# Graph convolution and expert layer on one core: nodes ranked by the neighbours left after TensorE's picks, and a third PSUM buffer for picked pairs

## The chip, the cores and the metric

One Trainium2 chip, one of its NeuronCores. The metric is the device time in microseconds (us) of one execution, lower is better. The engines are TensorE (PE in the rows), VectorE (DVE), ScalarE (ACT), GpSimd (POOL) and SyncE (SP); each runs its own instructions in program order and waits on semaphores for the others.

## The reference

1250 nodes with 512 features, 41,250 edges sorted by destination (18 to 57 per node, 33 on average).

```python
def _graph_conv_max(x, src, dst, W_rel, b, W_root):
    agg = jax.ops.segment_max(x[src], dst, num_segments=N)
    agg = jnp.where(jnp.isfinite(agg), agg, 0.0)
    return agg @ W_rel.T + b + x @ W_root.T
...
h = relu(_graph_conv_max(layernorm(x), src, dst, W1_rel, b1, W1_root))
h = relu(_graph_conv_max(h, src, dst, W2_rel, b2, W2_root))
x = x + h
...
logits = layernorm(x) @ Wr                    # 8 experts
probs = softmax(logits, axis=0)
vals, idx = top_k(probs.T, 512)               # 512 nodes per expert
h = gelu(einsum('ecd,edf->ecf', x_norm[idx], W1) + b1)
out_e = einsum('ecf,efd->ecd', h, W2) + b2
x = x + zeros.at[idx].add(vals * out_e)
```

## The kernel before, in words

**Tiles of nodes.** The 1250 nodes are ranked by a key and cut into NQ = 10 tiles of 128 partitions. Tile 0 holds the 98 lightest nodes (LIGHT) and, once more, the 30 heaviest (SHADOW), whose work it shares with tile 3 (HEAVY), which holds the 128 heaviest. The ranks of the others go round so that heavy and light tiles alternate.

**Two ways to a neighbour's row.** The maximum over a node's neighbours is taken from two sources. The rows of a layer are kept in SBUF as ten chunks of 125 nodes, each in three bf16 parts (`hot`). For each node up to two neighbours are picked from every chunk, and TensorE fetches these 20 rows with one-hot matrices (`slots`): six matmuls make a pair of rows, ten pairs per tile (`pairs(k, js)`, L1161), in PSUM buffers `pp0` and `pp1` in turn. VectorE folds each pair into `acc` (`pe_pair`, L900). What the picks leave of a list is fetched from HBM by indirect DMAs that GpSimd issues (`gathers`, L845), two per pair of rows, into a ring of six pairs (`mem`); VectorE folds those into `accg` (`pool_pair`, L911; the first one in `first_three`, L917, the second and third together at L929, in tile 3 L923 and L911). A tile needs as many of these gathered pairs as the longest rest in it, rounded up to even and halved, and at least 6.

**One tile on TensorE** (`pe_tile`): pairs 0 and 1; turn the aggregate of the tile before (L1099, after `fin`) and multiply it by W_rel (L1132) in two halves around pair 2; pairs 3 and 4; turn the tile's own rows; pair 5; multiply by W_root (L1120); pairs 6 to 9; in layer 2 also the turned normalized rows and the logits of the tile before. `prow` holds three banks: `pt0` and `pt1` for turned rows and `pg` for the product; `pl` is a bank of its own for logits.

**One tile on VectorE** (`vec_tile`): `first_three`, pairs 1 to 5, a loop over the gathered pairs from the fourth on (all but two of them), pairs 6 and 7, a gathered pair, pair 8, the last gathered pair, pair 9, merge (L987 in layer 1, L985 in layer 2), then the aggregate `agg` that TensorE waits for (`fin`). The loop so has as many turns as the tile's gathered pairs less 5.

**Before the tiles**, in this order on VectorE: degrees and offsets from the sorted destinations; ranks by degree (an all-against-all comparison, L446, partly on ScalarE, L437); a record (node, offset, degree) scattered to its rank in HBM (`recd`) and read back by SyncE; the moments of the input rows; then for the ranked nodes the list of neighbours (72 indices, L560), the picks (L599 to L628), three rounds that strike picks out (L639), and the sorting of what is left (L660, L664). ScalarE and TensorE meanwhile norm and transpose, and split the rows into bf16 parts (`middle`, `low`). When VectorE has the starts of the tiles (`meta1`), ScalarE loads them into registers, one load per tile (L731), writes index columns (L741), and turns packed picks into one-hot matrices (L709, L711). GpSimd fetches the tiles' own rows (`first_rows`, `input_rows`) ahead of the first gather.

**Between the layers** the rows of layer 1 are clamped (L934), scattered to HBM (L861), and read again in chunks.

Of the kernel before, what the change touches and what calls it, by code (L numbers as in the profile page):

```python
# [76 lines left out]
def build(nc, x, src, dst, w1_rel, b1, w1_root, w2_rel, b2, w2_root, wr, fw1, fb1, fw2, fb2, out):  # L77
    with ExitStack() as ctx:
# [166 lines left out]
        ph, po = ([pp[i][:, u, :] for u in range(2)] for i in range(2))  # L245
        pl = ps("pl", [P, 512])
# [4 lines left out]
            li gr xt xte hb ge ob oe du dg dd dy xo bp wy""".split()  # L251
# [106 lines left out]
        for lo, hi in PARTS:  # L358
            s.dma_start(big_x[lo:hi, HQ:NQ, :], xc[lo:hi, HQ:NQ, :]).then_inc(S["x"], 16)
# [45 lines left out]
        cv.link(v.tensor_scalar(key[:, :], deg[:, :], 0.0, 8191.0, ALU.max, ALU.min))  # L405
        cv.link(v.scalar_tensor_tensor(key[:, :], key[:, :], 2048.0, node[:, :], ALU.mult, ALU.add))
# [8 lines left out]
        def row_on_all(col, diagf):  # L415

            after(t, cv, cv.do(spread(col, diagf)))
            return [ct.do(t.matmul(prow[:, i:i + 512], ones[:, :], diagf[:, i:i + 512], start=True, stop=True))
                    if i + 512 <= NS else
                    ct.do(t.matmul(prow[:, i:NS], ones[:, :], diagf[:, i:NS], start=True, stop=True))  # L420
                    for i in range(0, NS, 512)]

        for i, n in enumerate(row_on_all(key[:, :], diag)):
            after(a, ct, n)
            hi = min(512 * i + 512, NS)
            n_row = ca.do(a.activation(keyrow[:, 512 * i:hi], prow[:, 512 * i:hi], ACT.Copy))

        cv.do(v.tensor_copy(rec[:, :, 0], node[:, :]))
        cv.do(v.tensor_copy(rec[:, :, 1], off[:, 0:NQ]))
        cv.do(v.tensor_copy(rec[:, :, 2], deg[:, :]))  # L430
        cv.do(v.tensor_copy(rec[:, :, 3], deg[:, :]))

        after(a, ca, n_row)
        by_act = [q for q in range(NQ) if q % 5 in (1, 3)]
        n_act = {}
        for q in by_act:
            n_act[q] = ca.link(a.activation(junk_a[:, :], keyrow[:, 0:N], ACT.Sign, bias=key[:, q:q + 1], scale=-1.0,  # L437
                                          accum_out=rank[:, q:q + 1]))
# [17 lines left out]
        for q in range(NQ):  # L456
            n = cv.do(v.bn_stats(st[0:CN, q, :], big_x[0:CN, q, :]))
# [24 lines left out]
        for q in range(NQ):  # L482
            s.wait_ge(s_run[q], 16)
# [1184 lines left out]
```

## Time and profile before

| | us |
|---|---|
| median of 3 runs (937.76 to 938.67) | 938.34 |
| the profiled execution: its own time | 937.75 |
| its span in the trace | 935.9 |
| TensorE busy / weight loads | 701.5 / 319.2 |
| VectorE busy | 679.0 |
| GpSimd busy | 552.9 |
| ScalarE busy | 270.0 |

Busy time alone names no bound here: TensorE and VectorE are both busy for about three quarters of the span and hand work to each other in every tile. The stages have to be read one by one. Starts are in us from the span's start; a row's bracket says how long its engine was idle before it and what ended that.

### The profile page before, as it was taken

Reading aid. Unit: us, or ns where it says so; the run is one execution under the profiler, and the core shown is the slowest. Engines: PE = TensorE matmul, PEld = TensorE weight load, DVE = VectorE, ACT = ScalarE, POOL = GpSimd, SP = SyncE. Lnnn points to the kernel's source line nnn. Section 1 sums busy time; section 2 is a strip of 40 time slices with the busy share of each in tenths; the row PEclk is TensorE's granted clock in tenths of the full one; section 3 lists DMA queues with packets and bytes.
Section 4 is the critical chain, followed back from the end, with each engine's and each line's share of the span. In section 5 each row is a group of like instructions: output and inputs, shape, how many; then the busy total and the mean of one; then the engine's idle time right before and its main releaser. Section 6 shows DMA issues by size and latency. Waiting matters only on the chain.

```text
span 935.9 us, 9704 instructions
## 1 busy us (share of the span) xinstructions
PE 701.5 (75%) x2541; PEld 319.2 (34%) x2541; DVE 679.0 (73%) x1233; ACT 270.0 (29%) x389; POOL 552.9 (59%) x537
## 2 busy tenths in 40 slices
PE   0218658885888788773698948887887697899996
PEld 0105223332333333321243424343433353354442
DVE  3679957888788888845898878888898697832110
ACT  0356260222221222203344314431442132022222
POOL 5554265767777776766566677667565000766644
PEclk9858879998899999977999979998999899999999
DMA  5816265666777675669566777677665300686746
GB/s 137 251 12 198 83 213 174 205 207 175 219 217 212 201 215 166 200 205 252 155 186 211 223 206 240 210 227 238 201 177 161 102 1 1 210 237 106 142 73 85
DMA packets 64770, 162.18 MB, mean 173 GB/s; under 512 B 16383, under 2 KB 20755, under 8 KB 64709
## 3 DMA queue, kind: packets, MB, share of 16 engines
q0 software_dynamic: 40448, 124.74, 48.0%
q1 hardware_dynamic: 17004, 17.16, 6.5%
q10 hardware_dynamic: 7272, 19.74, 6.3%
q8 instruction: 20, 0.33, 0.2%
q14 instruction: 26, 0.21, 0.1%
HBM read 143.37 MB, written 18.11 MB: 173 GB/s over the span
## 4 chain that ended last, share of the span: by engine, by line
DVE 35%; PE 31%; issue 15%; DMA 9%; POOL 4%; DVEq 2%; ACT 1%; POOLq 0%; SPq 0%; ACTq 0%
PE pp L1161 9%; DVE acc L900 8%; DMA mem<-tab,ic 7%; DVE weights L911 7%; PE prow L1132 5%; PE pp L1559 5%; PE pp L1572 5%; PE prow L1099 3%; PE prow L1120 2%; POOL mem L845 2%; DVE mem L1399 2%; DVE mem L615 1%; PE pp L1342 1%; DVE acc L985 1%; DVE mem L607 1%
## 5 line engine op out<-in xcount | busy, mean ns | idle before, releaser
L845 POOL DMA_INDIRECT mem<-tab,ic x372 | 395.7, 1064 | 187.6 <-issue 110.7
L1161 PE MATMUL pp<-weights,slots 128*128 128x512 bf16 x1200 | 302.8, 401 | 105.1 <-DVE acc L900 81.2
L900 DVE TENSOR_TENSOR acc<-acc,pp 128x1024 f32<-128x1024 f32 x180 | 219.3, 1218 | 26.5 <-PE pp L1161 19.1
L1161 PEld LDWEIGHTS pp<-weights,slots 128*128 128x128 bf16 x1200 | 116.3, 102 | 292.1 <-DVE acc L900 105.0
L911 DVE TENSOR_TENSOR weights<-weights,mem 128x1024 f32<-128x1024 f32 x128 | 157.0, 1226 | 17.2 <-DVE weights L911 11.7
L1132 PE MATMUL prow<-weights,aggT 128*128 128x512 f32 x160 | 80.9, 632 | 13.7 <-ACT aggT L1209 13.7
L1120 PE MATMUL prow<-weights,rootT 128*128 128x512 f32 x160 | 74.0, 605 | 0.0
L1611 POOL DMA_INDIRECT out<-mem,node_of x28 | 44.1, 1574 | 41.7 <-ACT mem L1589 35.3
L1600 POOL DMA_INDIRECT mem<-xnd,slot_of x20 | 21.6, 1078 | 77.1 <-DVE weight_of L1534 71.3
L1540 DVE COPY weights<-prow 128x512 f32<-128x512 f32 x28 | 18.0, 686 | 67.1 <-PE prow L1099 67.1
L1209 ACT ACTIVATE aggT<-prow 128x512 f32<-128x512 f32 x20 | 11.9, 597 | 166.8 <-PE prow L1099 166.8
L1559 PE MATMUL pp<-weights 128*128 128x512 f32 x112 | 49.3, 593 | 0.9 <-DVE weights L1540 0.9
L1572 PE MATMUL pp<-weights,mem 128*128 128x512 f32 x112 | 49.3, 593 | 0.8 <-ACT mem L1580 0.8
L711 ACT ACTIVATE slots<-slots,ones 128x2560 bf16<-128x2560 bf16 x20 | 48.6, 2430 | 0.7
L709 ACT ACTIVATE slots<-slots,npcol 128x2560 bf16<-128x2560 bf16 x20 | 48.4, 2421 | 0.5 <-ACT weights L741 0.4
L1132 PEld LDWEIGHTS prow<-weights,aggT 128*128 128x128 f32 x160 | 30.2, 199 | 43.3 <-issue 22.1
L1204 ACT ACTIVATE rootT<-prow 128x512 f32<-128x512 f32 x20 | 12.0, 598 | 114.2 <-PE prow L1099 114.2
L929 DVE TENSOR_TENSOR weights<-mem 128x1024 f32 x18 | 22.1, 1225 | 25.5 <-SPq L810 23.5
L1120 PEld LDWEIGHTS prow<-weights,rootT 128*128 128x128 f32 x160 | 28.7, 189 | 33.2 <-issue 33.2
L917 DVE TENSOR_TENSOR acc<-mem,pp 128x1024 f32<-128x1024 f32 x20 | 24.4, 1221 | 18.4 <-PE pp L1161 7.4
L503 PE MATMUL pp<-ident,weights 128*128 128x128 f32 x64 | 11.2, 358 | 29.8 <-ACT weights L505 21.8
L1589 ACT ACTIVATE mem<-pp,weight_of 128x512 f32<-128x512 f32 x28 | 19.3, 688 | 45.9 <-PE pp L1572 45.9
(349 smaller groups left out, 820.6 us busy)
## 6 DMA issues: line engine op xcount, KB each, us to landing
slots<-ttd ACTq DMA_DIRECT2D x20, 640.0 KB, 5.7
mem<-tab,ic POOLq DMA_INDIRECT x372, 3.7
weights<-in_L_ffn_W SPq DMA_DIRECT2D x9, 512.0 KB, 6.1
weights<-in_L_ffn_W ACTq DMA_DIRECT2D x7, 512.0 KB, 4.2
xnd<-xin ACTq DMA_DIRECT2D x10, 256.0 KB, 3.1
mem<-in_x SPq DMA_DIRECT2D x2, 1120.0 KB
tab<-mem SPq DMA_DIRECT2D x1, 2240.0 KB
weights<-in_L_gnn_W_rel SPq DMA_DIRECT2D x2, 1024.0 KB, 12.2
```

The costliest lines, as they stand in the source:

```text
L709: a.activation(sel[u], sel[u], ACT.Abs, bias=npcol[:, :]).then_inc(s_hot[u], 1)
L711: a.activation(sel[u], sel[u], ACT.Relu, bias=ones[:, 0:1], scale=-1.0).then_inc(s_hot[u], 1)
L845: g.indirect_dma_start(ring[:, h * PAIR + k, :], None, tables[l], bass.IndirectOffsetOnAxis(ic[:, j * PAIR + k:j * PAIR + k + 1], 0))\
L900: v.tensor_tensor(acc[:, :, :], acc[:, :, :], pp[j % 2][:, :, :], ALU.max).then_inc(S["pa"], 1)
L911: v.tensor_tensor(accg, accg, in_ring(slot), ALU.max).then_inc(S["done"], 1)
L1099: ins = t.transpose(dst_bank[:, c * P:c * P + P], in_[:, c * P:c * P + P], ident[:, :])
L1120: t.matmul(pg, rootT[:, c, :], wroot[l][:, c, :], start=False, stop=False)
L1132: ins = t.matmul(pg, aggT[:, c, :], wrel[l][:, c, :], start=False, stop=c == C - 1)
L1161: ins = t.matmul(pp[j % 2][:, i, :], sel[u][:, j * KP + i, :], hot[:, j, w, :], start=w == 0, stop=w == 2)
L1559: ins = t.matmul(pp[0][:, f, :], w1s[:, i + 1, c, f * P:f * P + P], rowsT[i % 2][:, c, :], start=c == 0, stop=c == C - 1)
L1572: ins = t.matmul(pp[1][:, b % 2, :], hidden[i % 2][:, f, b * P:b * P + P], w2s[:, i + 1, f, :], start=f == 0, stop=f == FC - 1)
L1611: g.indirect_dma_start(out, bass.IndirectOffsetOnAxis(node_of[:, i + 1, b:b + 1], 0), own_row[i % 2 * 4 + b], None, compute_op=ALU.add).th ...
```

## The change

1. **Ranking.** Lists of neighbours are now read and picked from for the nodes in their given order, and the key of the ranking is what the picks leave of a list (`nvalid`), no longer the degree. The record carries all of it: node, count left, fallback, 20 picks, and the 64 places of the list with the picks struck out (87 floats, where it had 4). After it is read back only the split of the 30 heaviest nodes is left: their rest is divided between tile 3 and tile 0 at source row 875, no longer by position.
2. **PSUM.** The banks of `pt0` and `pt1` become a third buffer for picked pairs; the buffers are used in turn over all tiles. All turned rows and the logits share the bank `pl`, with new waits on their evacuation. TensorE now waits for the pair two before instead of one before.
3. **Start of layer 1.** The one-hot matrices of tile 0 are made in two halves with an event each; index columns of tiles 0 and 1 come first; the splitting (`low`, `middle`) is spread differently; the second and third gathered pair of tile 0 are taken after pair 2.
4. **End of layer 1.** The last tile is clamped straight from PSUM (`clamp_last`), and ScalarE's copy of it waits for that.

With the reference's input the numbers of gathered pairs, worked out from the graph on paper by the two keys, are, for tiles 0 to 9: before 6, 8, 10, 14, 8, 9, 11, 7, 9, 11, in total 93; now 8, 7, 9, 13, 6, 8, 11, 6, 8, 10, in total 86. Both layers use the same lists.

```diff
-        cv.link(v.tensor_scalar(key[:, :], deg[:, :], 0.0, 8191.0, ALU.max, ALU.min))
+        n = cv.do(v.tensor_copy(starti[:, :], off[:, 0:NQ]))
+        after(g, cv, n)
+        for q in range(NQ):
+            g.indirect_dma_start(runs[:, q, :], None, srcp,
+                                 bass.IndirectOffsetOnAxis(starti[:, q:q + 1], 1)).then_inc(s_run[q], 16)
...
+        cv.link(v.tensor_tensor(nvalid[:, :], deg[:, :], nvalid[:, :], ALU.subtract))
+        cv.link(v.tensor_scalar(key[:, :], nvalid[:, :], 0.0, 8191.0, ALU.max, ALU.min))
...
+        cv.do(v.tensor_copy(rec[:, :, 1], nvalid[:, :]))
+        cv.do(v.scalar_tensor_tensor(rec[:, :, 3:3 + TC], tsub[:, :, :], -float(CN), tval[:, :, :], ALU.add, ALU.mult))
...
-        v.wait_ge(S["recs"], 96)
+        v.wait_ge(S["recs"], 80)
+        cv.do(v.tensor_copy(scnt[:, :], recs[:, :, 1]))
+        cv.link(v.tensor_copy(node[:, :], recs[:, :, 0]))
...
+        upto, past = rest_of[:, HEAVY, :], rest_of[:, 0, :]
+        cv.do(v.scalar_tensor_tensor(upto, upto, upper[:, :], upto, ALU.is_le, ALU.mult))
+        n = cv.link(v.scalar_tensor_tensor(past, past, lower[:, :], past, ALU.is_gt, ALU.mult))
...
+        buffers = [pp[0][:, :, :], pp[1][:, :, :], prow[:, 0:1024].rearrange("p (u d) -> p u d", u=2)]
...
-                v.tensor_tensor(acc[:, :, :], acc[:, :, :], pp[j % 2][:, :, :], ALU.max).then_inc(S["pa"], 1)
+                v.tensor_tensor(acc[:, :, :], acc[:, :, :], buffers[(k * PAIRS + j) % 3], ALU.max).then_inc(S["pa"], 1)
...
                 t.wait_ge(S["fin"], k + 1)
-                four(pt1, agg, "aT")
+                if k == NQ - 1:
+                    t.wait_ge(S["rTe"], NQ + 1)
+                if k > NQ:
+                    t.wait_ge(S["lge"], k - NQ)
+                four(pl[:, :], agg, "aT")
...
-                    if j > 1 or k:
-                        t.wait_ge(S["pa"], k * PAIRS + (j - 1))
+                    if j > 2 or k:
+                        t.wait_ge(S["pa"], k * PAIRS + (j - 2))
...
+            def clamp_last(q):
+                v.wait_ge(S["gn"], q + 1)
+                v.tensor_scalar(stage[:, q, :], pg, 0.0, TOP, ALU.max, ALU.min).then_inc(S["hc"], 1)
```

What the change moves, at three places. First VectorE right after the degrees, before (the names: `deg` degrees, `rec` the record, `mem` scratch space):

```order
L402 TENSOR_TENSOR deg<-pl,off 128x10 [waits c_vec,c_pe]
L405 TENSOR_SCALAR key<-deg 128x10 [waits c_vec]
L406 SCALAR_TENSOR_TENSOR key<-key,node 128x10 [waits c_vec]
L411 TENSOR_TENSOR mem<-ident,key 128x1280 [waits c_vec]
L428 CAST rec<-node 128x10
L429 CAST rec<-off 128x10
```

and VectorE around the ranking now, far behind it:

```order
L518 TENSOR_TENSOR nvalid<-deg,nvalid 128x10 [waits c_vec]
L519 TENSOR_SCALAR key<-nvalid 128x10 [waits c_vec]
L520 SCALAR_TENSOR_TENSOR key<-key,node 128x10 [waits c_vec]
L423 TENSOR_TENSOR mem<-ident,key 128x1280 [waits c_vec]
L527 COPY mem<-node 128x10
L528 COPY mem<-nvalid 128x10
L529 TENSOR_SCALAR mem<-fbk 128x10
L530 SCALAR_TENSOR_TENSOR mem<-mem 128x10x20
L536 MATCH_REPLACE mem<-mem 128x64 x10
L536 MATCH_REPLACE mem<-mem 128x64 [waits c_vec] x20
L554 TENSOR_SCALAR mem,rank<-mem,key 128x1250 [waits c_vec,c_act]
```

The ranking has moved behind the picks and behind the thirty instructions that strike them out.

Second ScalarE between the packed picks and the first one-hot matrix. Before (ten register loads L731, two index columns, one matrix):

```order
L531 ACTIVATE weights<-prow 125x512 [waits c_pe] x2
L692 ACTIVATE mem<-pp 100x256 [waits c_pe]
L696 DMA ttd<-mem 100x128 [waits c_act]
L696 DMA ttd<-mem 100x128
L703 DMA slots<-ttd 128x2560 [waits s_bits]
L731 TENSOR_LOAD meta [waits c_vec]
```

and now, where `weights<-prow` are the evacuations of `low` and `middle`, and the load L753 after them stands eight times in a row:

```order
L747 ACTIVATE weights<-weights,fb_,good 128x56
L717 DMA slots<-ttd 128x1280 [waits s_bits,c_act]
L717 DMA slots<-ttd 128x1280
L593 ACTIVATE weights<-prow 125x512 [waits c_pe]
L585 ACTIVATE weights<-prow 125x512 [waits c_pe]
L593 ACTIVATE weights<-prow 125x512 [waits c_pe]
L585 ACTIVATE weights<-prow 125x512 [waits c_pe]
L593 ACTIVATE weights<-prow 125x512 [waits c_pe] x2
L753 TENSOR_LOAD meta
L753 ISA x2
```

Six evacuations and eight loads now stand between the transfer of the picks and the instruction that makes a matrix of them, where ten loads and two index columns stood.

Third TensorE at the start of tile 0 now; `pp0`, `pp1` and `prow` are the three buffers, and `pl` takes the turned rows:

```order
L1217 MATMUL pp0<-weights,slots0 128x512 x5
L1217 MATMUL pp1<-weights,slots0 128x512 x6
L1217 MATMUL prow<-weights,slots0 128x512 x6
L1217 MATMUL pp0<-weights,slots0 128x512 [waits s_pa]
L1217 MATMUL pp0<-weights,slots0 128x512 x5
L1217 MATMUL pp1<-weights,slots0 128x512 [waits s_pa]
L1217 MATMUL pp1<-weights,slots0 128x512 x5
L1149 MATMUL pl<-ident,mem 128x128 [waits s_xs]
```

The first wait for VectorE (`s_pa`) stands before the fourth pair, where it stood before the third; the order of TensorE's work inside a tile is as before.

## Rows read from the trace of the kernel before

**Rows 1.** Stages: length, busy PE PEld DVE ACT POOL, clock, DMA share, GB/s.

```profile
0.00:125.00 125.00, 45.12 (x160) 27.08 (x160) 90.45 (x486) 48.01 (x76) 57.78 (x80) 0.80 0.49 142
125.00:407.00 282.00, 229.00 (x843) 95.46 (x844) 230.50 (x204) 68.32 (x58) 202.46 (x191) 0.95 0.67 200
...
431.00:732.00 301.00, 235.91 (x925) 105.48 (x923) 259.12 (x282) 103.39 (x175) 194.65 (x187) 0.94 0.67 203
```

**Rows 2.** The page's costliest groups: the gathers, busy, mean ns, idle before.

```profile
L845 POOL DMA_INDIRECT mem<-tab,ic x372 | 395.7, 1064 | 187.6 <-issue 110.7
```

**Rows 3.** VectorE in order of time, layer 1: start, length, line.

```profile
151.51 1.23 DVE L987 TENSOR_TENSOR acc<-acc,weights 128x1024 f32<-128x1024 f32 x1
...
267.16 1.22 DVE L987 TENSOR_TENSOR acc<-acc,weights 128x1024 f32<-128x1024 f32 x1
...
276.83 2.54 DVE L900 TENSOR_TENSOR acc<-acc,pp 128x1024 f32<-128x1024 f32 x2 [1.68 <-PE pp L1161]
...
282.40 1.23 DVE L911 TENSOR_TENSOR weights<-weights,mem 128x1024 f32<-128x1024 f32 x1 [0.19 <-DVE weights L911]
283.81 1.23 DVE L911 TENSOR_TENSOR weights<-weights,mem 128x1024 f32<-128x1024 f32 x1 [0.19 <-DVE weights L911]
...
293.63 1.23 DVE L987 TENSOR_TENSOR acc<-acc,weights 128x1024 f32<-128x1024 f32 x1
...
404.85 1.23 DVE L987 TENSOR_TENSOR acc<-acc,weights 128x1024 f32<-128x1024 f32 x1
```

**Rows 4.** TensorE in order of time, tile 5 of layer 1.

```profile
269.16 0.66 PE L1099 MATMUL prow<-ident,agg 128*128 128x128 f32 x4 [0.63 <-DVE agg L992]
...
283.61 2.75 PE L1161 MATMUL pp<-weights,slots 128*128 128x512 bf16 x12
```

**Rows 5.** VectorE's first turn after the heavy tile, and its wait.

```profile
247.71 1.23 DVE L929 TENSOR_TENSOR weights<-mem 128x1024 f32 x1 [2.87 <-SPq L810]
```

**Rows 6.** VectorE in order of time, the merges of layer 2.

```profile
460.75 1.23 DVE L985 SCALAR_TENSOR_TENSOR acc<-weights,acc 128x1024 f32<-128x1024 f32 x1
...
584.71 1.23 DVE L985 SCALAR_TENSOR_TENSOR acc<-weights,acc 128x1024 f32<-128x1024 f32 x1 [0.15 <-DVE acc L900]
...
612.47 1.23 DVE L985 SCALAR_TENSOR_TENSOR acc<-weights,acc 128x1024 f32<-128x1024 f32 x1
...
729.23 1.23 DVE L985 SCALAR_TENSOR_TENSOR acc<-weights,acc 128x1024 f32<-128x1024 f32 x1
```

**Rows 7.** VectorE before the tiles, in order of time.

```profile
38.25 1.51 DVE L446 TENSOR_SCALAR_CACHE_REDUCE mem<-mem,key 128x1250 f32<-128x1250 f32 x1 [4.84 <-ACT mem L426]
...
48.37 6.03 DVE L457 BATCH_NORM_STATS2 xnT<-mem 125x6 f32<-125x512 f32 x10
...
58.84 0.15 DVE L541 CAST k<-k0i 128x1 f32<-128x1 int32 x1 [0.76 <-DMA k0i<-recd]
...
68.67 0.53 DVE L599 SCALAR_TENSOR_TENSOR mem<-mem 128x360 f32<-128x360 int32 x1 [4.52 <-DMA mem<-srcp,starti]
...
95.46 0.09 DVE L639 MATCH_VALUE_LOAD LT<-mem 128x8 f32 x1
...
95.67 0.08 DVE L639 MATCH_VALUE_LOAD LT<-mem 128x8 f32 x1
```

**Rows 8.** ScalarE in order of time, the first index columns.

```profile
118.72 1.00 ACT L741 ACTIVATE weights<-weights,fb_,good 128x56 f32 x2 [7.99 <-DVE LT L664]
```

**Rows 9.** GpSimd in order of time, the first gathers of layer 1.

```profile
121.84 0.94 POOL L845 DMA_INDIRECT mem<-tab,ic  x1 [5.17 <-DMA ic<-weights]
123.09 0.95 POOL L845 DMA_INDIRECT mem<-tab,ic  x1 [0.30 <-issue]
```

**Rows 10.** TensorE in order of time, the first picked pairs of layer 1.

```profile
125.10 6.56 PE L1161 MATMUL pp<-weights,slots 128*128 128x512 bf16 x18 [15.28 <-ACT slots L711]
```

**Rows 11.** TensorE in order of time, after the last tile of layer 1.

```profile
408.66 6.09 PE L1132 MATMUL prow<-weights,aggT 128*128 128x512 f32 x8 [0.69 <-ACT aggT L1209]
```

**Rows 12.** GpSimd in order of time, the last scatter of layer 1.

```profile
416.29 1.00 POOL L861 DMA_INDIRECT tab<-weights,nodeo  x1 [0.53 <-DVE weights L934]
```

More of the change, by code:

```diff
@@ L54 @@
 FIRST = 2
+EARLY, LATE = range(0, NC // 2), range(NC // 2, NC)
 DOWN = 5
@@ L417, in row_on_all @@
             after(t, cv, cv.do(spread(col, diagf)))
[L418 to L438, printed above, removed]
@@ L454, in build @@
-        v.wait_ge(S["x"], 64)
+            return [ct.do(t.matmul(bank[:, 0:min(512, NS - i)], ones[:, :], diagf[:, i:min(i + 512, NS)],
+                                   start=True, stop=True))
+                    for i, bank in zip(range(0, NS, 512), (ph[0], ph[1], po[0]))]
+        cv.do(v.memset(half3[:, :], 1.5))
+        cv.link(v.tensor_scalar(k0s[:, :], shm[:, :], 2.0, -1.0, ALU.mult, ALU.add))
+        cv.do(v.tensor_scalar(lower[:, :], shm[:, :], float(SHARED), None, ALU.mult))
+        cv.do(v.tensor_scalar(upper[:, :], shm[:, :], float(SHARED - LIMIT), float(LIMIT), ALU.mult, ALU.add))
@@ L505, in build @@
                 evs.append(ca.do(a.activation(wt[:, k, :], b[:, :], ACT.Copy)))
+        for lo, hi in ((0, HQ), (HQ, NQ)):
+            for q in range(lo, hi):
+                v.wait_ge(s_run[q], 16)
+            if lo == 0:
+                after(v, cv, cv.n)
+            n = cv.do(v.scalar_tensor_tensor(lists[:, lo:hi, :], runs[:, lo:hi, 0:LW], 1.0, within[:, lo:hi, 0:LW],
+                                             ALU.add, ALU.mult))
+            n_max, n_below = {NC + 1: n, NC: n}, {NC - 1: n}
+            for c in range(NC - 1, -1, -1):
+                if c:
+                    after(v, cv, n_max[c + 1])
+                    if c == NC - 1:
+                        after(v, cv, n)
+                    n_below[c - 1] = cv.do(v.scalar_tensor_tensor(
+                        below[c % 2][:, lo:hi, :], lists[:, lo:hi, :], float(CN * c), lists[:, lo:hi, :],
+                        ALU.is_le, ALU.mult))
+                after(v, cv, n_below[c])
+                if c == 0:
+                    after(v, cv, cv.n)
+                m = lists if c == NC - 1 else below[(c + 1) % 2]
+                for q in range(lo, hi):
+                    n_max[c] = cv.do(v.max(out=tops[:, q, c, :], in_=m[:, q, 0:MAXR]))
@@ L633, in build @@
-        low(NC - 3)
-        middle(NC - 1)
-        for i in range(3):
-            for q in range(NQ):
-                if i:
-                    after(v, cv, n - NQ + 1 + q)
-                m = cv.do(v.match_replace(out=rest_of[:, q, :], in_to_replace=taken[:, q, 8 * i:8 * i + 8],
-                                          in_values=rest_of[:, q, :] if i else lists[:, q, :], imm_value=0.0))
-            n = m
-        n_taken = n
+        cv.do(v.tensor_copy(nodef[:, :], node[:, :]))
+        cv.link(v.tensor_copy(nodeo[:, :], node[:, :]))
@@ L697, in build @@
                 .then_inc(S["bits"], 16)
-        after(g, ca, n_low[NC - 1])
-        first_rows(range(0, HQ))
         def selectors(q):
```

303 lines of the change are left out of this document (166 added, 137 removed).

## The prediction

> **What bounds the kernel now.** I read the stages first, then VectorE in order of time inside them, then the engine that ends VectorE's waits. The stages [rows 1] show four parts: 125 us before the tiles, 282 us of layer 1, 301 us of layer 2, and behind them a part that the change leaves alone. In the tile stages VectorE is busy 230.5 of 282 and 259.1 of 301 us, TensorE 229.0 and 235.9. That names no winner, so I go into one tile.
>
> Merges cut VectorE's order into tiles. Tile 5 of layer 1 (9 gathered pairs, so 4 loop turns) lasts 293.63 − 267.16 = 26.47 us [rows 3]. Inside it the loop turns follow each other every 1.41 us (282.40 to 283.81), and the only real wait is 1.68 us for picked pair 3 [rows 3], which TensorE makes after turning and multiplying the aggregate; that order is not changed. So such a tile is a sum of VectorE's own work, and one gathered pair more or less is one turn: **T(p) = 26.47 + 1.41 (p − 9)**.
>
> It has a floor, TensorE's. The aggregate is turned at 269.16, 2.0 after the merge; pairs 6 and 7 are made in the two halves of the 2.75 us from 283.61 [rows 4], so pair 6 is there at 285.0, 15.8 after the turn. Behind pair 6 VectorE still has four picked and two gathered pairs, 6 × 1.2 = 7.2. The floor is 2.0 + 15.8 + 7.2 = **25.0 us**: below 8 gathered pairs fewer gathers bring nothing.
>
> In layer 2 tile 5 lasts 612.47 − 584.71 = 27.76 [rows 6]; T(p) = 27.76 + 1.41 (p − 9). TensorE has two more small jobs there (turned normalized rows, logits); I put its floor at 25.9, an estimate.
>
> What the rule leaves out is waiting for gathers at the heavy tile. GpSimd needs 1.25 us per gather (121.84 to 123.09, [rows 9]), so 2.5 per pair against VectorE's 1.41 in the loop, and the ring holds six pairs; long loops drain it, and the turn after the heavy tile waits 2.87 us for a gather [rows 5]. By the rule tiles 1 to 9 of layer 1 sum to 248.0 (8, 10, 14, 8, 9, 11, 7, 9, 11 pairs); from merge to merge they take 404.85 − 151.51 = 253.3 [rows 3]. So 5.3 are extra waits. In layer 2: rule 259.3, measured 729.23 − 460.75 = 268.5 [rows 6], extra 9.2.
>
> **The change, part by part.**
>
> *Fewer gathers in tiles 1 to 9.* Now 7, 9, 13, 6, 8, 11, 6, 8, 10. The rule with its floor gives 25.0 + 26.47 + 32.11 + 25.0 + 25.06 + 29.29 + 25.0 + 25.06 + 27.88 = 240.9, so −7.1. In all 28 of 372 gathers go [rows 2]; tiles 1 to 9 lose 9 pairs per layer, 18 gathers or 22.5 us of GpSimd's time, five of the pairs by the end of tile 4. That should take most of the extra waits: I take 4.2 of 5.3. If none go it is −7.1, if all go −12.4. **Layer 1: −11.3.** Layer 2: 251.3 by the rule, −8.0, and 5.2 of 9.2 extra waits (none −8.0, all −17.2). **Layer 2: −13.1** with rounding.
>
> *Tile 0 gets two pairs more* (6 to 8). In layer 2 GpSimd works ahead of it during the change of layers and it is VectorE's: 2 × 1.41 = **+2.8**. In layer 1 it belongs to the start.
>
> *The third buffer.* VectorE does not wait for picked pairs except for pair 3, whose place in TensorE's program stays, and TensorE's waits for VectorE lie in the shadow of the 7.2 us above. It can give back what a late VectorE costs TensorE; I take it at nothing on its own, since the floor of 25.0 is a chain that passes through no buffer. The sharing of one bank by turned rows and logits adds waits on evacuations that ScalarE makes at once; ScalarE is busy 68 of 282 us [rows 1]. Cover: TensorE is behind VectorE there anyway in tiles over 8 pairs; without it each costs about an evacuation, 0.5 us. The Trainium skill ("TensorE: Matmul & The Clock Gate", section "HAM oscillation — how this bites in real kernels") reports a kernel in which double-buffering PSUM gave no further gain, 126.6 to 125.5 us; by it the sum stays as it is, and the rows above say so by themselves.
>
> *The change of layers.* The clamp from PSUM saves a copy, about 0.5, in a chain whose 6.09 us product [rows 11] stays. GpSimd idled only 0.53 before the last scatter [rows 12], so the gain is bounded by it, plus up to half a microsecond of shorter waits: **−1.0** (between 0 and −1.3).
>
> *Before the tiles.* The ranking moves behind the picks. VectorE's first comparison stands at 38.25 after a wait of 4.84 for the row of keys [rows 7], so what precedes it ends at 33.4. From there the moments now follow at once (6.0, row at 48.37), with some small operations and the fetch of the lists: 44.5. The lists' work took 68.67 to 95.46, 26.8: now 71.3. Key and spread 1.5: 72.8. VectorE fills the record and strikes out the picks (one per 0.21, 95.46 to 95.67; thirty take 6.3): 79.8. That covers the row of keys, 4.84 again. Ranks, scatter and reading back took 38.25 to 58.84, 20.6: now **100.4**. The records are 22 times longer. A page of the Trainium skill ("DMA: Bandwidth & Descriptors", section "Specifications") puts transfers under 512 bytes below line rate; 16 and 348 bytes are both below, no row shows how the length bears on it, and the sum takes the measured 20.6. Bounds of that step: 20.6, and 20.6 + 6 if each of the ten scatters takes as long to issue as a gather with 2 KB rows and lands later.
>
> From the strikes' end (95.46 + 6.3 = 101.8) to the first matmul of picked pairs (125.10, [rows 10]) were 23.3 us. From 100.4 plus 1.5 for the split it would be 125.2. On top: six evacuations and eight loads on ScalarE in front of the first one-hot matrix. Before, ten loads lay in the 7.99 us ahead of 118.72 [rows 8], in the shadow of VectorE's sorting (L664). Now they follow `low(9)`, which VectorE's sorting does not cover, and `n_starts` waits for counts behind TensorE work of this stage, whose mean granted clock is 0.80 [rows 1]. Half a matrix instead of a whole one gives 2.4 back. I take +3.3 (bounds −3 and +9): first matmul at **128.5**.
>
> GpSimd's `first_rows(0..4)` now come after `low(9)`: five at 1.25, so the first gather starts at about 128 and not 121.84 [rows 9]. Tile 0 needs 8 pairs: 128 + 8 × 2.5 = 148, 2.5 to land, and 4.7 for the last gathered pair, pair 9 and what stands between: merge at 155.2, before 151.51: **+3.7** (−2 to +9).
>
> **Sum:** +3.7 − 11.3 − 1.0 + 2.8 − 13.1 = **−18.9**, from 937.75 to 918.9 for the profiled execution. The median of the runs was 938.34, 0.6 above it, so 919.5.
>
> **Rivals.**
>
> *All waits go.* If the third buffer and fewer gathers together remove every extra wait: −12.4 and −17.2, and the sum is −24.1; with the start at its good end −26 to −28: about **912**. For it: the waits are for gathers [rows 5]. Against: at 13 pairs the loop has 8 turns at 1.41 against 2.5 per pair, still faster than GpSimd.
>
> *No extra waits go,* or the shared bank eats what goes: −7.1 − 8.0 instead of −11.3 − 13.1 is 9.3 less: **928.8**. For it: tile 3 is still the heaviest by far. With half of them gone 924.
>
> *The start is dearer.* ScalarE's chain (loads, evacuations, one-hot) and `first_rows` behind it at +9: **925**.
>
> *The other side: slower.* One mechanism: the chain key, row, ranks, scatter, read back, split, starts, one-hot now follows the picks, and nothing of the tiles can start before it. The tiles win 22.6 in my sum (11.3 + 1.0 + 13.1 − 2.8). It decides from there: if the first merge comes later than 151.5 + 22.6 = 174, the kernel is slower. A landing of the long records at some 20 us instead of the few it was would do it: about **941**. Against: the ten scatters are spread over the comparisons and carry 435 KB in all; the stage ran at 142 GB/s [rows 1], at which that is 3 us.
>
> *The ranking doesn't thin the lists as worked out* (counts as before): only +3.7 and −1.0 stay, **941**. The counts are from the graph, so this is remote.
>
> **Chances.** The sum as forecast, within some 4 us: 0.45; all waits go 0.15; part or none of the waits go 0.2; dearer start 0.15; slower 0.03; the rest, both small changes cancelling, 0.02. A difference within 0.2% (1.9 us) can hardly be told from none. The range reaches from 910 (all waits go, good start) to 927 (dearer start, or few waits go); faster by over 0.2%: 0.95, the same 0.02, slower 0.03.
>
> **What would show it.** The first comparison of ranks at about 80, the split at about 100, the first matmul of picked pairs near 128.5, the first gather near 128, tile 0's merge near 155. Tile 5 of layer 1 (8 pairs) at 25.1 from merge to merge and tile 7 (6 pairs) at 25.0, not 22.2: if light tiles fall below 25, the floor is wrong. From first to last merge 242.0 in layer 1 and 255.4 in layer 2. Waits for gathers after tile 3 smaller than 2.87. The forecast fails most easily at the start, whose terms are moved chains rather than rows, and at the extra waits, of which I only chose a share.

## The result, and the profile after

The changed kernel takes 946.02 us (median of 12 runs, 938.73 to 949.06) against 937.89 (12 runs, 936.06 to 940.8): ratio **1.007, 95% interval 1.0044 to 1.0095**. It is slower by 8 us where 19 us less were forecast. Its times also spread more: 10 us from lowest to highest against 5.

The profiled execution took 944.79 us, its span is 942.9. Below, "answers to [rows n]" means the same view as that group of rows, taken from the changed kernel. The stages after, cut at the same places of the program (length, busy PE, PEld, DVE, ACT, POOL, granted clock, DMA share, GB/s; the mark x counts records, and an fp32 matmul leaves two; answers to [rows 1]):

```profile
0.00:134.00 134.00, 54.03 (x171) 29.76 (x172) 89.08 (x482) 49.86 (x81) 58.80 (x81) 0.86 0.48 137
134.00:416.00 282.00, 229.57 (x832) 98.94 (x830) 221.40 (x197) 66.67 (x54) 181.62 (x176) 0.92 0.63 189
...
440.00:740.00 300.00, 243.00 (x932) 111.73 (x931) 253.66 (x292) 104.28 (x177) 177.99 (x173) 0.91 0.65 196
```

VectorE and GpSimd do less, 9 and 21 us in layer 1, and the layer is not shorter. TensorE's busy time has not fallen, and its granted clock has gone from 0.95 and 0.94 to 0.92 and 0.91. The gathers fell as said (row of the page, answers to [rows 2]):

```profile
L883 POOL DMA_INDIRECT mem<-tab,ic x344 | 358.4, 1042 | 216.3 <-issue 117.0
```

The merges of VectorE that bound the layers, first and last of each (answer to [rows 3, 6]):

```profile
156.69 1.22 DVE L1035 TENSOR_TENSOR acc<-acc,weights 128x1024 f32<-128x1024 f32 x1
...
414.24 1.23 DVE L1035 TENSOR_TENSOR acc<-acc,weights 128x1024 f32<-128x1024 f32 x1
...
472.80 1.23 DVE L1033 SCALAR_TENSOR_TENSOR acc<-weights,acc 128x1024 f32<-128x1024 f32 x1
...
734.52 1.23 DVE L1033 SCALAR_TENSOR_TENSOR acc<-weights,acc 128x1024 f32<-128x1024 f32 x1
```

| us | before | forecast | after | after less forecast |
|---|---|---|---|---|
| first merge | 151.5 | 155.2 | 156.7 | +1.5 |
| layer 1, first to last merge | 253.3 | 242.0 | 257.6 | +15.5 |
| change of layers, to the next merge | 55.9 | 57.7 | 58.6 | +0.9 |
| layer 2, first to last merge | 268.5 | 255.4 | 261.7 | +6.3 |
| from there to the end | 206.7 | 206.7 | 208.4 | +1.7 |

The miss is in layer 1. TensorE in order of time in the changed kernel, at the start of tile 7 (start, length; in brackets the idle before and what ended it; answers to [rows 4]):

```profile
332.35 0.78 PE L1149 MATMUL pl<-ident,agg 128*128 128x128 f32 x4 [2.90 <-DVE agg L1040]
333.81 3.78 PE L1186 MATMUL prow<-weights,aggT 128*128 128x512 f32 x4 [0.69 <-ACT aggT L1265]
337.38 2.54 PE L1217 MATMUL pp<-weights,slots 128*128 128x512 bf16 x6
339.76 1.88 PE L1186 MATMUL prow<-weights,aggT 128*128 128x512 f32 x4
```

The first half of the W_rel product (L1186, two fp32 matmuls, so x4) takes 3.78 us, the second, as many, 1.88; pair 2 between them takes 2.54 and not 1.46. Before, the first half took 1.98 in every tile of layer 1 and in all but one of layer 2; now six of nine in layer 1 take 3.2 to 3.8, and four of nine in layer 2. The stretches of one such tile (277.52 is its product), same columns as the stages:

```profile
270.00:273.30 3.30, 3.30 (x16) 1.35 (x14) 3.30 (x4) 0.00 (x0) 1.49 (x2) 1.00 0.46 189
...
277.50:280.70 3.20, 3.18 (x5) 1.20 (x6) 2.56 (x3) 0.00 (x0) 0.00 (x0) 0.60 0.24 72
280.70:282.30 1.60, 1.60 (x7) 0.68 (x5) 0.14 (x1) 0.00 (x0) 1.07 (x2) 0.74 0.00 0
282.30:284.30 2.00, 2.00 (x7) 0.81 (x7) 1.22 (x1) 0.05 (x1) 1.70 (x2) 1.00 0.70 172
```

The granted clock is 1.00 (2.4 GHz) up to the idle, 0.60 and 0.74 behind it, and then 1.00 again: the first of these stretches lies mostly, the second about half at the lower level of 1.2 GHz. VectorE's waits for picked pairs in tile 7 of layer 1:

```profile
339.96 1.22 DVE L938 TENSOR_TENSOR acc<-acc,pp 128x1024 f32<-128x1024 f32 x1 [2.59 <-PE pp L1217]
342.98 1.22 DVE L938 TENSOR_TENSOR acc<-acc,pp 128x1024 f32<-128x1024 f32 x1 [1.79 <-PE pp L1217]
...
351.25 1.22 DVE L938 TENSOR_TENSOR acc<-acc,pp 128x1024 f32<-128x1024 f32 x1 [2.89 <-PE pp L1217]
```

The same tile in the run `fill10_l1` (described below), where its product runs at the high clock:

```profile
330.23 1.22 DVE L939 TENSOR_TENSOR acc<-acc,pp 128x1024 f32<-128x1024 f32 x1 [1.68 <-PE pp L1221]
...
338.50 1.22 DVE L939 TENSOR_TENSOR acc<-acc,pp 128x1024 f32<-128x1024 f32 x1 [2.89 <-PE pp L1221]
```

So the first wait, 2.59 us, is the one that the slow product adds; the 2.89 us are there at either clock, and belong to the floor of a tile of 6 pairs. The tile has 6 gathered pairs instead of 7 and lasts 358.51 − 330.34 = 28.17 us, where it lasted 348.41 − 322.94 = 25.47 before and lasts 25.21 in `fill10_l1`.

What comes ahead is one idle of 2.8 to 2.9 us before the aggregate's turn. Before, it was 0.63 there [rows 4], behind two others of 0.89 and 0.72 (TensorE in the kernel before, pairs 0 and 1 of tile 5, and the product after the turn):

```profile
264.89 1.46 PE L1161 MATMUL pp<-weights,slots 128*128 128x512 bf16 x6 [0.89 <-DVE acc L900]
267.07 1.47 PE L1161 MATMUL pp<-weights,slots 128*128 128x512 bf16 x6 [0.72 <-DVE acc L900]
...
270.50 1.98 PE L1132 MATMUL prow<-weights,aggT 128*128 128x512 f32 x4 [0.69 <-ACT aggT L1209]
```

TensorE waited for VectorE before pair 0, before pair 1 and before the turn. With a third buffer both pairs are made ahead of time, and what is left of the waiting comes in one piece, and right in front of the product that VectorE's pair 3 is waiting for. The kernel before has an idle longer than that in the tiles of layer 1, but elsewhere. Here in tile 6 of layer 1, TensorE and then the granted clock of its stretches:

```profile
316.94 5.75 PE L1161 MATMUL pp<-weights,slots 128*128 128x512 bf16 x18 [4.10 <-DVE acc L900]
```

```profile
316.90:319.00 2.10, 2.06 (x8) 0.79 (x9) 2.01 (x2) 0.00 (x0) 1.79 (x2) 0.75 0.67 168
319.00:321.00 2.00, 2.00 (x6) 0.73 (x5) 2.00 (x3) 0.00 (x0) 1.39 (x3) 0.50 0.74 214
321.00:323.00 2.00, 1.84 (x8) 0.66 (x7) 1.85 (x3) 0.00 (x0) 1.70 (x2) 0.91 0.77 184
```

Its clock falls too, to 0.50, but on pairs 8, 9 and 0, which at 1.9 us each still keep up with VectorE, and it is back at the product.

### The profile page after: what moved, and what is told of

It is laid out like the page before. It is cut to its first block, busy times and chain, and to the rows that moved or that the text cites. A ratio compares the mean times of both kernels' runs of the same rounds, so it can differ in the third digit from the quotient of the medians.

```text
span 942.9 us, 9527 instructions
## 1 busy us (share of the span) xinstructions
PE 717.4 (76%) x2541; PEld 331.4 (35%) x2541; DVE 660.1 (70%) x1215; ACT 270.1 (29%) x391; POOL 517.2 (55%) x509
## 4 chain that ended last, share of the span: by engine, by line
PE 34%; DVE 30%; issue 18%; POOL 7%; DMA 7%; DVEq 2%; ACT 2%; POOLq 0%; SPq 0%; ACTq 0%
PE prow L1186 8%; DVE acc L938 7%; PE pp L1217 5%; PE pp L1617 5%; DVE weights L949 5%; PE pp L1630 5%; DMA mem<-tab,ic 4%; PE prow L1170 3%; PE prow L1217 3%; POOL mem L883 2%; PE pl L1149 2%; DVE mem L1457 2%; DVE mem L507 1%; DVE acc L1033 1%; PE prow L1149 1%
## 5 line engine op out<-in xcount | busy, mean ns | idle before, releaser
L883 POOL DMA_INDIRECT mem<-tab,ic x344 | 358.4, 1042 | 216.3 <-issue 117.0
L1217 PE MATMUL pp<-weights,slots 128*128 128x512 bf16 x804 | 205.4, 401 | 52.9 <-DVE acc L938 25.3
L938 DVE TENSOR_TENSOR acc<-acc,pp 128x1024 f32<-128x1024 f32 x120 | 146.1, 1218 | 35.1 <-PE pp L1217 30.8
L949 DVE TENSOR_TENSOR weights<-weights,mem 128x1024 f32<-128x1024 f32 x114 | 139.9, 1227 | 12.5 <-DVE weights L949 9.4
L1217 PEld LDWEIGHTS pp<-weights,slots 128*128 128x128 bf16 x804 | 80.9, 103 | 175.7 <-issue 65.5
L1186 PE MATMUL prow<-weights,aggT 128*128 128x512 f32 x160 | 96.1, 734 | 13.7 <-ACT aggT L1265 13.7
L1217 PE MATMUL prow<-weights,slots 128*128 128x512 bf16 x396 | 101.3, 394 | 4.3 <-DVE weights L992 2.8
L938 DVE TENSOR_TENSOR acc<-acc,prow 128x1024 f32<-128x1024 f32 x60 | 73.0, 1217 | 14.9 <-PE prow L1217 12.5
L1217 PEld LDWEIGHTS prow<-weights,slots 128*128 128x128 bf16 x396 | 39.8, 101 | 61.8 <-issue 22.1
L1149 PE MATMUL pl<-ident,agg 128*128 128x128 f32 x80 | 16.0, 332 | 48.4 <-DVE agg L1040 31.5
L1186 PEld LDWEIGHTS prow<-weights,aggT 128*128 128x128 f32 x160 | 34.1, 225 | 49.1 <-issue 27.1
```

The costliest lines, as they stand in the source:

```text
L883: g.indirect_dma_start(ring[:, h * PAIR + k, :], None, tables[l], bass.IndirectOffsetOnAxis(ic[:, j * PAIR + k:j * PAIR + k + 1], 0))\
L938: v.tensor_tensor(acc[:, :, :], acc[:, :, :], buffers[(k * PAIRS + j) % 3], ALU.max).then_inc(S["pa"], 1)
L949: v.tensor_tensor(accg, accg, in_ring(slot), ALU.max).then_inc(S["done"], 1)
L1149: ins = t.transpose(dst_bank[:, c * P:c * P + P], in_[:, c * P:c * P + P], ident[:, :])
L1186: ins = t.matmul(pg, aggT[:, c, :], wrel[l][:, c, :], start=False, stop=c == C - 1)
L1217: ins = t.matmul(buffers[(k * PAIRS + j) % 3][:, i, :], sel[u][:, j * KP + i, :], hot[:, j, w, :], start=w == 0, stop=w == 2)
```

## The experiments

Two theories at first. *Clock*: the third buffer gathers TensorE's idle into one stretch ahead of the product, and the clock falls on the critical path. *Rivals*: the shared bank's waits cost the time; or the lighter tiles do it, whatever the buffers.

**Waits for the pair one before** (`one_before`), buffers, bank and ranking as changed:

```diff
-                    if j > 2 or k:
-                        t.wait_ge(S["pa"], k * PAIRS + (j - 2))
+                    if j > 1 or k:
+                        t.wait_ge(S["pa"], k * PAIRS + (j - 1))
```

> The changed kernel, but TensorE waits for the pair one before, as before the change, instead of two before; the third buffer, the shared bank and the ranking stay. Theory (clock): running ahead gathers TensorE's idle time into one stretch of 2.8 us ahead of the aggregate's turn, and the granted clock falls, so the first half of the W_rel product takes 3.2 to 3.8 us instead of 1.98. Then this kernel shows three short idles (0.9, 0.7, 0.6), the half product at 1.98 in all tiles, layer 1 at 243 us from first to last merge (now 257.6), layer 2 at 256 (now 261.7), and 918 to 925 us in all. Rival (bank): the waits of the shared bank for turned rows cost the time; then nothing changes, 942 to 948. Rival (light tiles): with fewer gathers TensorE waits less often but longer whatever the buffers; then at most 5 us are gained, 938 to 944.

930.39 us, ratio 0.9929 (0.9901 to 0.9956). TensorE in the same tile as the stretches above:

```profile
267.45 1.46 PE L1217 MATMUL prow<-weights,slots 128*128 128x512 bf16 x6 [0.89 <-DVE acc L938]
269.63 1.47 PE L1217 MATMUL pp<-weights,slots 128*128 128x512 bf16 x6 [0.72 <-DVE acc L938]
271.73 0.66 PE L1149 MATMUL pl<-ident,agg 128*128 128x128 f32 x4 [0.63 <-DVE agg L1040]
273.07 1.98 PE L1186 MATMUL prow<-weights,aggT 128*128 128x512 f32 x4 [0.69 <-ACT aggT L1265]
```

Three short idles and 1.98 again, in all nine tiles of layer 1 (layer 2: in eight of nine). Layer 1 is 243.7 us long, layer 2 259.2. A stricter wait makes the kernel 15.6 us faster. The bank is still shared, so it is not the bank; the lists are as light, so it is not these alone. The time is 5 us above the range expected: in the profiled execution (927.92 us) layer 2 is 3.2 us longer than the 256 expected and the first merge comes 2.0 us later than in the changed kernel, and the median lies another 2.5 us higher.

**Filling the idle** (`fill8`): eight matmuls without use in front of the wait for the aggregate.

```diff
-                t.wait_ge(S["fin"], k + 1)
...
+                if k % NQ != NQ - 1:
+                    for w in range(FILL):
+                        t.matmul(pl[:, :], sel[(k + 1) % 2][:, 0, :], hot[:, 0, 0, :], start=True, stop=True)
+                t.wait_ge(S["fin"], k + 1)
```

> The changed kernel with eight bf16 matmuls (128x512) more per tile, into the shared bank just before TensorE waits for the aggregate; their result is overwritten. 18 x 8 matmuls more, 1.7 us of work per tile at the high clock. Theory (clock): the idle of 2.8 us becomes about 1.1, the clock stays, the half product takes 1.98 us: 918 to 928 us although there is more work. Rivals (bank, light tiles): more work on TensorE cannot make it faster: 944 to 955.

932.65 us, 0.9949 (0.9924 to 0.9975): 144 matmuls more and 13 us less, but 5 us above the range expected. The idle ahead of the turn is now 1.0 to 1.2 us in layer 1, and still four of nine first halves in layer 1 take 3.1 to 3.7 us; layer 1 is 249.3 long, layer 2 260.7. In layer 2 the fillers hold up the turn in the tiles of 6 pairs (28.0 us instead of 25.9 for tile 7).

**Ten fillers, in layer 1 alone** (`fill10_l1`), FILL = 10 and `if k < NQ - 1`:

> The changed kernel with ten filling matmuls ahead of the aggregate's turn in layer 1 alone. With eight in both layers the idle there was 1.07 us and four of nine half products of layer 1 were still slow; in layer 2 fillers held up the turn in tiles of 6 pairs. Theory (clock): idle about 0.6 us now, at most two slow half products in layer 1, layer 1 at 243 to 246 us from first to last merge (257.6 in the changed kernel), layer 2 as in the changed kernel (262): 928 to 934 us. If the length of this idle does not matter, layer 1 stays at 249 or more.

932.05 us, 0.993 (0.9901 to 0.9958). TensorE at the same place:

```profile
265.12 2.32 PE L1181 MATMUL pl<-weights,slots 128*128 128x512 bf16 x10
268.08 0.66 PE L1150 MATMUL pl<-ident,agg 128*128 128x128 f32 x4 [0.64 <-DVE agg L1041]
269.42 1.98 PE L1190 MATMUL prow<-weights,aggT 128*128 128x512 f32 x4 [0.69 <-ACT aggT L1269]
```

All nine products of layer 1 are at the high clock, and layer 1 takes 242.5 us, between these merges:

```profile
156.24 1.23 DVE L1036 TENSOR_TENSOR acc<-acc,weights 128x1024 f32<-128x1024 f32 x1
...
398.78 1.23 DVE L1036 TENSOR_TENSOR acc<-acc,weights 128x1024 f32<-128x1024 f32 x1
```

257.6 − 242.5 = 15.1 us are what the clock costs in layer 1, at unchanged buffers, waits and lists. The tiles say it one by one: the six whose product was slow in the changed kernel are now 1.7 to 3.0 us shorter (2.9, 3.0, 1.7, 1.7, 3.0 and 2.7, which is all of it), the three others are as long as before to 0.02 us. Layer 2 is left as changed, and is 260.6 with slow products in it.

**The third buffer alone, on the kernel before** (`before_third`): buffers in turn, turned rows and logits in `pl`, the wait for the pair two before.

```diff
-                v.tensor_tensor(acc[:, :, :], acc[:, :, :], pp[j % 2][:, :, :], ALU.max).then_inc(S["pa"], 1)
+                v.tensor_tensor(acc[:, :, :], acc[:, :, :], buffers[(k * PAIRS + j) % 3], ALU.max).then_inc(S["pa"], 1)
...
-                four(pt1, agg, "aT")
+                four(pl[:, :], agg, "aT")
...
-                    if j > 1 or k:
-                        t.wait_ge(S["pa"], k * PAIRS + (j - 1))
+                    if j > 2 or k:
+                        t.wait_ge(S["pa"], k * PAIRS + (j - 2))
```

> The kernel before with the third PSUM buffer alone: turned rows and logits in the shared bank, TensorE waits for the pair two before. Ranking and start as before, 93 gathered pairs. Theory (clock): the third buffer by itself makes the kernel slower, since the idle of 2.8 us ahead of the aggregate's turn appears here too. The run with the degree key after the change has nearly this tile stage; less its later first merge (155.8 against 151.5) it says 969.7 - 4.3, less the pair more of tile 0 in both layers: 960 to 966 us, half products at over 3 us in most tiles. Rival (the buffer is harmless, the new start or the lighter tiles do it): 936 to 940.

959.87 us, 1.0221 (1.019 to 1.0253): **the buffer, with the shared bank and the wait that come with it, costs some 20 us** on its own, just under the range expected. TensorE in its first tile, and the clock of the product:

```profile
153.71 0.66 PE L1100 MATMUL pl<-ident,agg 128*128 128x128 f32 x4 [2.80 <-DVE agg L993]
155.05 2.96 PE L1137 MATMUL prow<-weights,aggT 128*128 128x512 f32 x4 [0.69 <-ACT aggT L1214]
```

```profile
155.50:158.00 2.50, 2.50 (x5) 0.83 (x4) 1.86 (x2) 0.00 (x0) 0.00 (x0) 0.58 0.12 37
```

The lists are the old ones, so the rival of the light tiles falls as well. All first halves of layer 1 take 2.9 us or more here.

**Ranking by degree again**, with each of three orders of TensorE. The edit:

```diff
-        cv.link(v.tensor_scalar(key[:, :], nvalid[:, :], 0.0, 8191.0, ALU.max, ALU.min))
+        cv.link(v.tensor_scalar(key[:, :], deg[:, :], 0.0, 8191.0, ALU.max, ALU.min))
```

> The changed kernel with the ranking by degree again (one operand); the order of the start, the third buffer and the bank stay. Gathered pairs by tile are then 7, 8, 10, 14, 8, 9, 11, 7, 9, 11, in all 94 instead of 86. Theory (clock): the third buffer costs here as well, the longer loops come on top: the rule gives +7 in layer 1 and +7 in layer 2: 952 to 960, half products at over 3 us in most tiles. Rival (light tiles): the heavier lists bring back the short waits and the high clock: 936 to 944, no slower than with the new ranking.

> Waits for the pair one before, as in the run of 930.4 us, but ranked by degree (94 pairs). The price of the ranking where the clock stays up and TensorE does not run ahead: by the rule +7 and +8 in the layers, less 1.4 twice in tile 0, plus some waits for gathers, so 944 to 950 us, 14 to 20 above 930.4. With the waits of the change the ranking was worth 23.6; if it is worth as much here, the clock has no part in that difference.

> Pair 2 ahead of the aggregate as in the fastest run so far (907.1), but ranked by degree (94 gathered pairs, tiles 7, 8, 10, 14, 8, 9, 11, 7, 9, 11). It says what the ranking is worth where the clock stays up. If VectorE's own work decides (1.41 us a turn, floor 23.9 in layer 1): +7 in layer 1, +8 in layer 2, less 1 in tile 0, so 921 us. Rival: the lists are worth as much as with the order of the change, 23.6 us (969.7 less 946.0): 931 or more.

| us, and ratio to the kernel before | by what is left | by degree | worth |
|---|---|---|---|
| waits two before (the change) | 946.0, 1.007 | 969.7, 1.0346 (1.0323 to 1.0369) | 23.6 |
| waits one before | 930.4, 0.9929 | 945.7, 1.0087 (1.0064 to 1.0111) | 15.3 |
| two before, pair 2 first (below) | 907.1, 0.9672 | 928.9, 0.9914 (0.9882 to 0.9946) | 21.8 |

The ranking is worth 15 to 24 us, depending on TensorE's order. With waits one before, 15.3 lies in the expected 14 to 20; the layers grow by 9.1 and 9.3 us where the rule says 7 and 8, and a start that is 1.1 us earlier gives some back. With waits two before I expected 952 to 960 us, and 969.7 is 10 above it: by degree all nine first halves of layer 1 are slow (3.3 to 3.8 us) and not six, and five of nine in layer 2 and not four, so part of the 23.6 is the clock again. The rival stated for the changed order fell clearly: heavy lists do not bring the clock back.

That the ranking is worth 21.8 and not 14 with pair 2 first I had wrong too: layer 2 by degree is 264.2 long and not the 259.6 expected, layer 1 241.4 and not 239.1. All nine products of both layers run at 3.70 us there, so it is not the clock. The heavy tile 3, with one pair more, alone takes 2.8 and 3.1 us more instead of the rule's 1.4; the rest of the difference stays open.

**Pair 2 ahead of the aggregate** (`two_first`): the third buffer is free for pair 2 at the merge, 2 us before the aggregate.

```diff
-                pairs(k, (0, 1))
+                pairs(k, (0, 1, 2))
                 if q:
                     neighbours(k - 1)
                     neighbours_product(k - 1, (0, 1))
-                pairs(k, (2,))
```

> The changed kernel, but picked pair 2 of a tile is made before the turn and product of the aggregate (pairs 0, 1, 2, then both halves of the product, then pairs 3 and 4). The third buffer is free for it as soon as pair 9 of the tile before is folded, at the merge, 2 us before the aggregate. Theory (clock): the stretch of 2.8 us is cut by 1.3 us of useful work into two idles under 1 us; the half product takes 1.98 us, and VectorE's wait for pair 3 (1.68) shrinks: 905 to 920 us. Rival (bank): unchanged waits, 940 to 946. If the clock falls all the same, as the idle before the merge is now the long one, 935 to 944.

**907.13 us, 0.9672 (0.9646 to 0.9698)**, the times within 3 us of each other. TensorE again at the turn:

```profile
261.58 1.47 PE L1217 MATMUL pp<-weights,slots 128*128 128x512 bf16 x6 [0.70 <-DVE acc L938]
263.68 0.66 PE L1149 MATMUL pl<-ident,agg 128*128 128x128 f32 x4 [0.63 <-DVE agg L1040]
265.03 3.70 PE L1186 MATMUL prow<-weights,aggT 128*128 128x512 f32 x8 [0.69 <-ACT aggT L1264]
```

VectorE waits 0.39 us where it waited 1.68 for pair 3 [rows 3]:

```profile
270.06 1.22 DVE L938 TENSOR_TENSOR acc<-acc,prow 128x1024 f32<-128x1024 f32 x1 [0.39 <-PE prow L1217]
```

The whole product takes 3.70 us for its four fp32 matmuls (x8) in all nine tiles of layer 1, and the idle is in two pieces under 1 us with useful work between. In layer 2 two of nine products still take 5.40 us. The tiles of 6 to 8 pairs now last 23.9 us, under the floor of 25.0, since 1.3 us of work have left the stretch from the turn to pair 6. Layer 1 is 232.1 us long, layer 2 251.6. It is 23 us less than with waits one before, where the order of the change is 16 more. In layer 1, where both have the high clock, seven of nine tiles are shorter by the 1.3 us that VectorE no longer waits for pair 3. That it takes the third buffer to get there is argued and not shown: pair 2 first was not run with waits one before, where pair 2 would have to wait for VectorE to fold pair 0 of the same tile.

**Two more steps on it.** `root_early` turns the tile's own rows between pairs 1 and 2, and has ScalarE copy them out before the aggregate; `ends_filled` puts eight fp32 matmuls ahead of the last turn of each layer, where TensorE idles 5 to 6 us; `ends_root_early` is both.

```diff
-                t.wait_ge(S["fin"], k + 1)
...
+                if k % NQ == NQ - 1:
+                    for w in range(8):
+                        t.matmul(pl[:, :], ident[:, :], wrel[l][:, 0, :], start=True, stop=True)
+                t.wait_ge(S["fin"], k + 1)
...
                 pairs(k, (0, 1))
                 if q:
+                    root(k)
+                pairs(k, (2,))
+                if q:
                     neighbours(k - 1)
                     neighbours_product(k - 1, (0, 1))
-                pairs(k, (2,))
```

> Pair 2 ahead of the aggregate, and the turn of the tile's own rows (0.6 us) moved as well, between pairs 1 and 2, into TensorE's idle before the merge; ScalarE copies them out before the aggregate. If TensorE's sum is the floor of the light tiles, their waits for pair 7 (0.8 to 2.6 us in tiles of 6 and 7 pairs) shrink by 0.6 each, some six tiles: 903 to 905 us. Rival: the added copy in the shared bank delays the aggregate's turn in all tiles: 908 to 915.

> Pair 2 ahead of the aggregate (907.1), and eight filling fp32 matmuls into the shared bank ahead of the last aggregate's turn of each layer, where TensorE idles 6 and 5 us and the product then runs at the low clock (5.87 us in layer 1 against 3.70). Theory (clock): both products take 3.7 us. In layer 2 nothing else bounds the chain, 2 us gained; in layer 1 GpSimd's scatters are nearly as late, at most 1: 904 to 906 us. Rival: the matmuls themselves delay the turn: 907 to 910.

> The same fillers on the kernel with the early turn of the own rows (906.1): by the same sums 903 to 905 us, if the two edits add up; the early turn alone could not be told from none.

906.09 (0.9651, 0.9623 to 0.9678), 912.08 (0.9718, 0.9676 to 0.9759) and 905.85 us (0.9656, 0.9635 to 0.9678). The early turn shortens layer 1 by 2.7 us (232.1 to 229.4), but the first merge and the change of layers come 1.1 us later each, and it can't be told from 907.1. All three times are above what was expected (903 to 905, 904 to 906 and 903 to 905). The fillers at the ends bring the clock back there and gain no time. TensorE at the end of layer 1, with fillers:

```profile
385.54 7.13 PE L1180 MATMUL pl<-weights,ident 128*128 128x512 f32 x16 [0.69 <-ACT rootT L1262]
392.51 0.60 PE L1149 MATMUL pl<-ident,agg 128*128 128x128 f32 x4
393.79 3.70 PE L1189 MATMUL prow<-weights,aggT 128*128 128x512 f32 x8 [0.69 <-ACT aggT L1267]
```

and without:

```profile
389.90 1.11 PE L1149 MATMUL pl<-ident,agg 128*128 128x128 f32 x4 [6.05 <-DVE agg L1040]
391.70 5.87 PE L1186 MATMUL prow<-weights,aggT 128*128 128x512 f32 x8 [0.69 <-ACT aggT L1264]
```

The product takes 3.70 instead of 5.87, but starts 2.1 later. Of that 1.0 comes from a later first merge, the rest from the fillers, which last 7.13 us where the idle was 6.05: they were sized too long. Of the 7 us by which the profiled span of `ends_filled` (911.7) exceeds that of `two_first` (904.9), 1.0 stand at the first merge, 1.6 in the change of layers, 2.2 in layer 2 and the rest behind it; why the places that the edit does not touch are slower stays open.

## Why the prediction was wrong, point by point

**Start.** Right, nearly step by step, as VectorE's first comparison, its first work on what was read back (after a wait of 9.85 us for it), TensorE's first pairs and GpSimd's first gather show (answers to [rows 7, 9, 10]):

```profile
79.05 1.52 DVE L554 TENSOR_SCALAR_CACHE_REDUCE mem<-mem,key 128x1250 f32<-128x1250 f32 x1
...
98.95 0.17 DVE L603 COPY scnt<-LT 128x10 f32<-128x10 f32 x1 [9.85 <-DMA LT<-recd]
```

```profile
129.45 5.30 PE L1217 MATMUL pp<-weights,slots 128*128 128x512 bf16 x12 [7.19 <-ACT slots L725]
```

```profile
129.43 0.95 POOL L883 DMA_INDIRECT mem<-tab,ic  x1 [0.30 <-issue]
```

79.8, 100.4, 128.5 and 128 were forecast; the merge came at 156.7 (155.2). The chain of records was read back 19.9 us after its first comparison (20.6 with the short records): 348 bytes cost nothing over 16.

**Fewer gathers in layer 1.** The rule (26.47 us at 9 pairs, 1.41 for each more or less, floor 25.0) holds where the clock does: `fill10_l1` has 25.17 (7), 26.47 (9), 33.02 (13), 25.17 (6), 25.18 (8), 29.30 (11), 25.21 (6), 25.17 (8), 27.85 (10), 242.5 in all against 242.0. The wait for a gather behind the heavy tile, which was to shrink from 2.87 us, is 1.44 there, but 2.09 in the changed kernel and 3.19 in `one_before`.

**The third buffer: the step that failed.** "I take it at nothing on its own": measured alone, with its wait and the shared bank, it costs 20 us, and in the changed kernel 15.6 against waits one before. I looked at what the waits hide in time, found the floor to be a chain without a buffer in it, and did not ask where TensorE's idle would go once it ran ahead, and at which clock the product would then run. The rows for it were there: short idles of 0.89, 0.72 and 0.63 us ahead of a product of 1.98, a granted clock of 0.50 after an idle of 4.10 in the kernel before itself, and in [rows 11] a product of 6.09 us at the end of layer 1, of which I wrote only that it stays. It is the same product that takes 3.70 at the high clock, and ahead of its turn TensorE was idle for 2.98 us:

```profile
406.86 1.12 PE L1099 MATMUL prow<-ident,agg 128*128 128x128 f32 x4 [2.98 <-DVE agg L992]
```

The prediction's sentence on the Trainium skill ("TensorE: Matmul & The Clock Gate", section "HAM oscillation — how this bites in real kernels") took from that page only that double-buffering PSUM gained nothing. That is one kernel's result and no rule: here the third buffer costs, 1.0221, with one order and is part of a gain, 0.9672, with another. The same section says that a TensorE which waits for a DMA between groups of matmuls comes back at the slow clock; here the waiting is for VectorE, and the trace agrees in six of nine tiles of layer 1.

**Layer 2.** The extra waits did not go as chosen: with the clock up (`one_before`) it is 259.2 long and not 255.4. I had 5.2 of 9.2 us going; 259.2 − 251.3 = 7.9 are left, so 1.3 go. Of the 7.9, 2.4 stand in the heavy tile 3, and 1.7 in tile 8, whose product is slow even in `one_before`. The changed kernel is another 2.5 longer (261.7 − 259.2) and has four slow products instead of one; as its waits differ too, how much of the 2.5 is the clock is not separated.

**Change of layers and end.** 58.6 against 57.7; this was not taken apart. The last product of layer 2 ran mostly at the low clock, 5.31 us where 3.70 is the fast one and was seen before. That fits the 1.7 at the end but is not shown to be it: in `one_before` this product takes 5.88 us, and from the last merge to the end there are 206.3 us, less than before.

Together: clock in layer 1 15.1, rest of layer 1 0.4, layer 2 6.3, start 1.5, change of layers 0.9, end 1.7: the 25.9 us between forecast and measured span. None of the rivals had the mechanism. The one for "slower" put it at the start, which cost 5.2 us in all, and the one in which the shared bank eats the gain fell with `fill10_l1`, which shares the bank and has the forecast length of layer 1. One sum was off as well: all waits gone with the start at −2 is −29.8 and not −26 to −28, so this rival reached down to 908.5.

Open: which idle lowers the clock is not settled. The same 2.80 us ahead of the turn went with a product of 3.22 us in tile 5 and of 1.98 in tile 6 of layer 1, and with eight fillers the first half was slow behind four idles of 1.02 to 1.07 us and fast behind five of 1.07 to 1.17, while three idles of 0.6 to 0.9 us with work between them were harmless in layer 1. No run here separates the length of an idle from its place in time.

## What to carry to other kernels

Before giving an engine with a clock that falls when idle more room to run ahead, ask where its idle will be afterwards: waits that were spread between pieces of work may come together in front of the one piece that others wait for. Look also at what is to be moved into the room that a buffer gives: the same third buffer cost 20 us alone and, with one pair put ahead of the wait, was part of a gain of 31. And price the parts of a change apart: the ranking was worth 15 to 24 us with every order tried and could not be seen in the total.

## What the runs showed of the hardware that was not expected

Work without use in front of a wait made the kernel faster: eight matmuls per tile, 13 us less. At times the granted clock was low behind an idle of about 1 us: with eight fillers the product behind an idle of 1.07 us ran at a granted clock of 0.63:

```profile
272.90:276.00 3.10, 3.07 (x5) 1.13 (x6) 2.46 (x3) 0.00 (x0) 0.00 (x0) 0.63 0.21 69
```

The same idle did not always have the same end: behind 2.80 us ahead of the turn the first half took 3.22 us in one tile of layer 1 and 1.98 in the next. The changed kernel's times spread over 10 us, those of `two_first` over 3 in four runs; whether that spread is the clock's is not shown, since `one_before` and `fill10_l1`, whose first halves in layer 1 are all fast in the trace, spread over 9 and 8.
